# Source rows gathered during the counting and carried by the placing scatter; one list stage; one barrier between stages

### What is the reference?

```python
def _L0_gnn_ref(x, edge_index, pos, W, att):        # edge_index = stack([src, dst])
    h = (x @ W.T).reshape(n, heads, hid)            # 8 heads of 16
    row, col = (edge_index[0], edge_index[1])
    alpha = al[row] + ar[col]                       # al, ar: h against the two halves of att
    alpha = jnp.where(alpha >= 0, alpha, NEG_SLOPE * alpha)
    alpha = jnp.exp(alpha) * pos[col][:, None]
    rowsum = jax.ops.segment_sum(alpha, row, num_segments=n)
    inv = 1.0 / rowsum + 1e-16
    alpha = alpha * inv[row]
    out = jax.ops.segment_sum(alpha[:, :, None] * h[col], row, num_segments=n)
    return out.reshape(n, heads * hid)

x = _layernorm(x + _L0_gnn_ref(x, edge_index, node_vec, L0_gnn_W, L0_gnn_att), axis=-1)
```

### What was edited?

Beside the counting, GpSimd gathers `x[src]` for the edges in their given order into a ring of four blocks, and SyncE puts each block by in HBM. Beside the placing, SyncE takes the blocks back, ScalarE sets the four words behind each row, and the scatter of list 0 carries 132 words an edge instead of 4. The first attention reads its source rows from that table by plain loads, in order. It also divides after the transpose: the sums of the exponents are turned for one column a head, so the reciprocal covers 128x32. The two list stages become one, with list 0's words read out of the wide table. A stage clears the semaphores of the stage before it, so that one barrier remains. Three memsets move from VectorE to GpSimd, and the node values are loaded from ScalarE's queue.

```diff
@@ phase
-        nc.clear_and_free_semaphores(sems)
-        nc.all_engine_barrier()
+        k.turns.stage_over(nc, sems)
...
+    def stage_over(self, nc, sems):
+        if self.before:
+            nc.clear_and_free_semaphores(self.before)
+        self.just_cleared = [h.num for h in self.before]
+        self.before = sems
@@ sort_edges, SyncE
+            def put_rows_by(b):
+                sp.wait_ge(fetched[b % 4], (b // 4 + 1) * (16 * TB))
+                sp.dma_start(block_rows(k.source_rows, b), with_row[:, b % 4, :, 0:D]).then_inc(put_by[b % 4], 16)
+            def take_rows_back(b, s, turn):
+                if b >= 4:
+                    sp.wait_ge(sent[0][b % 2], ((b - 4) // 2 + 1) * (16 * TB))
+                sp.dma_start(with_row[:, s, :, 0:D], block_rows(k.source_rows, b)).then_inc(row_back[s], 16)
             def counting(b, s, turn):
                 beside(load_x, 0, False)(b, s, turn)
                 beside(store_x, 3, False)(b, s, turn)
+                if b >= 3:
+                    put_rows_by(b - 3)
             def placing(b, s, turn):
                 two_slots(load_keys)(b, s, turn)
+                take_rows_back(b, s, turn)
                 beside(load_x, 0, True)(b, s, turn)
                 beside(store_x, 3, True)(b, s, turn)
...
+            for b in range(EDGE_BLOCKS - 3, EDGE_BLOCKS):
+                put_rows_by(b)
+            for q in range(4):
+                sp.wait_ge(put_by[q], 16 * len(range(q, EDGE_BLOCKS, 4)))
             all_blocks(EDGE_BLOCKS, placing, 4)
@@ sort_edges, ScalarE, placing
+                    if j == 0:
+                        if b >= 4:
+                            act.wait_ge(sent[0][b % 2], ((b - 4) // 2 + 1) * (16 * TB))
+                        act.copy(with_row[:, b % 4, :, D:XR], k.payload[0][:, b * TB:b * TB + TB, :]).then_inc(words_in, 1)
@@ sort_edges, GpSimd
+            def fetch(b):
+                if b >= 4:
+                    pool.wait_ge(put_by[b % 4], b // 4 * 16)
+                pool.nop(nofuse=True)
+                for j in range(TB):
+                    t = b * TB + j
+                    pool.indirect_dma_start(out=with_row[:, b % 4, j, 0:D], out_offset=None, in_=x,
+                                            in_offset=bass.IndirectOffsetOnAxis(ap=k.at_key[0][:, t:t + 1], axis=0)).then_inc(fetched[b % 4], 16)
+            pool.wait_ge(source_known, 1)
+            for b in range(EDGE_BLOCKS):
+                fetch(b)
             def send(b, s, turn):
                 for w in BOTH:
                     pool.wait_ge(place_ready[w], b + 1)
+                    if w == 0:
+                        pool.wait_ge(row_back[b % 4], b // 4 * 16 + 16)
+                        pool.wait_ge(words_in, b + 1)
...
+                        what = with_row[:, b % 4, j, :] if w == 0 else k.payload[w][:, b * TB + j, :]
-                                                in_=k.payload[w][:, b * TB + j, :], in_offset=None).then_inc(sent[w][s], 16)
+                                                in_=what, in_offset=None).then_inc(sent[w][s], 16)
@@ sorted_lists (one call for both lists)
+        def load_window(eng, h):
+            rows = k.sorted_words[0]
+            of = slice(h * HALF * P, (h + 1) * HALF * P)
+            eng.dma_start(window[:, h, 1:P + 1, :], rows[1 + of.start:1 + of.stop, :].rearrange("(t p) w -> t p w", p=P)).then_inc(loaded[0], 16)
+            eng.dma_start(window[:, h, 0, :], rows[of, :].rearrange("(t p) w -> t p w", p=P)[:, 0, :]).then_inc(loaded[0], 16)
+            eng.dma_start(window[:, h, P + 1, :], rows[2 + of.start:2 + of.stop, :].rearrange("(t p) w -> t p w", p=P)[:, P - 1, :]).then_inc(loaded[0], 16)
...
+            load_window(sp, 0)
...
+            load_window(act, 1)
@@ attend_layer0, GpSimd and SyncE
-                for j in range(TB):
-                    t = b * TB + j
-                    pool.indirect_dma_start(out=xs_rows[:, b % RING, j * D:(j + 1) * D], out_offset=None, in_=x,
-                                            in_offset=bass.IndirectOffsetOnAxis(ap=k.at_key[0][:, t:t + 1], axis=0)).then_inc(rows_in[b % RING], 16)
+            def load_xs(b):
+                if b >= RING:
+                    sp.wait_ge(v_done, b - RING + 1)
+                sp.dma_start(xs_rows[:, b % RING, :].rearrange("p (j c) -> p j c", j=TB),
+                             k.sorted_dram[0][1 + b * BLK:1 + (b + 1) * BLK, 0:D].rearrange("(j p) c -> p j c", p=P)).then_inc(xs_in[b % RING], 16)
+            for b in range(4):
+                load_xs(b)
             sp.wait_ge(zeros_set, 1)
-            edge_steps([(0, load)])
+            for b in range(EDGE_BLOCKS):
+                load(b, b % 4, b // 4)
+                if b + 4 < EDGE_BLOCKS:
+                    load_xs(b + 4)
@@ attend_layer0, TensorE and VectorE
+                    pe.matmul(p_sum[:, j * HEADS:(j + 1) * HEADS], asum[:, s % 2, j * P:(j + 1) * P], first_of_head, start=True, stop=True)
...
+                dve.reciprocal(inv[:, :], p_sum).then_inc(inv_done, 1)
+                dve.scalar_tensor_tensor(by_head, inv[:, :].rearrange("p (g c) -> p g c", c=1).to_broadcast([P, TB * HEADS, HID]), 1e-16, by_head,
+                                         ALU.add, ALU.mult).then_inc(scaled, 1)
...
-                dve.reciprocal(inv[:, :], asum[:, s % 2, :]).then_inc(inv_done, 1)
-                dve.scalar_tensor_tensor(out[:, s % 2, :], inv[:, :], 1e-16, osum[:, s % 2, :], ALU.add, ALU.mult).then_inc(out_done, 1)
```

More of the change, by code:

```diff
@@ L42 @@
 XA = D + 4
+XR = D + 4
 LAST = NODE_BLOCKS - 1
@@ L50, with __init__, take, phase @@
     pass
+class Turns:
+    def __init__(self, nc):
+        self.nums = list(nc.free_semaphores)
+        self.taken = 0
+        self.before, self.just_cleared = [], []
+    def take(self, nc, name):
+        num = self.nums[self.taken % len(self.nums)]
+        self.taken += 1
+        assert num not in self.just_cleared
+        return nc.alloc_semaphore(name, num=num)
+    def stage_over(self, nc, sems):
[3 more added lines that the diff above has]
+        self.before = sems
 @contextmanager
-def phase(nc, title):
+def phase(nc, k, title):
     with ExitStack() as ctx:
@@ L65, in sem @@
         def sem(name):
-            sems.append(nc.alloc_semaphore(f"{title}_{name}"))
+            sems.append(k.turns.take(nc, f"{title}_{name}"))
             return sems[-1]
         yield sb, ps, sem
-        nc.clear_and_free_semaphores(sems)
-        nc.all_engine_barrier()
+        k.turns.stage_over(nc, sems)
 def run_blocks(eng, blocks, body, unroll=2):
@@ L128, in setup @@
     R = len(k.vec_names)
-    with phase(nc, "setup") as (sb, ps, sem):
+    with phase(nc, k, "setup") as (sb, ps, sem):
         rc = sb("rc", [P, 2, P], I32)
@@ L292, in sort_edges @@
     BOTH = range(2)
-    with phase(nc, "sort") as (sb, ps, sem):
+    with phase(nc, k, "sort") as (sb, ps, sem):
         def pair(name, shape, dt=F32):
@@ L321, in sort_edges @@
         ranked, place_ready = two("ranked"), two("place_ready")
+        source_known, words_in = sem("source_known"), sem("words_in")
+        fetched, put_by, row_back = ([sem(f"{n}{q}") for q in range(4)] for n in ("fetched", "put_by", "row_back"))
         sent = [[sem(f"sent{w}{s}") for s in range(2)] for w in BOTH]
-        cleared, nv_in, nv_kept = sem("cleared"), sem("nv_in"), sem("nv_kept")
+        cleared, nv_clear, nv_in, nv_kept = sem("cleared"), sem("nv_clear"), sem("nv_in"), sem("nv_kept")
         x_in, stored = ([sem(f"{n}{q}") for q in range(4)] for n in ("x_in", "stored"))
@@ L607, in _ @@
         def _(pool):
+            pool.memset(nv[:, :], 0.0).then_inc(nv_clear, 1)
+            pool.memset(xv[:, :, :].rearrange("p q (j c) -> p q j c", c=XA)[:, :, :, D:XA], 0.0).then_inc(cleared, 1)
+            pool.memset(tail[:, :], 0.0).then_inc(cleared, 1)
+            def fetch(b):
[9 more added lines that the diff above has]
+                fetch(b)
             def send(b, s, turn):
@@ L621, in sort_edges, with sorted_lists, pair @@
         block.__exit__(None, None, None)
-def sorted_lists(nc, k, which):
-    table = k.sorted_dram[which]
-    with phase(nc, f"lists{which}") as (sb, ps, sem):
-        words = sb("words", [HALF, 3, 2, P, 4])
[L630 to L635, removed]
+def sorted_lists(nc, k):
+    BOTH = range(2)
+    with phase(nc, k, "lists") as (sb, ps, sem):
+        def pair(name, shape):
+            return [sb(f"{name}{w}", shape) for w in BOTH]
+        words = sb("words", [HALF, 3, 2, P, 4])
+        window = sb("window", [HALF, 2, P + 2, 4])
+        key, key_before, key_behind = ((window[:, :, i:i + P, 0], words[:, (1, 0, 2)[i], :, :, 0]) for i in (1, 0, 2))
+        other, edge_weight = words[:, 0, :, :, 1], words[:, 0, :, :, 2]
+        same, is_end, diff = (pair(n, [HALF, 2, P]) for n in ("same", "is_end", "diff"))
+        weight = sb("weight", [HALF, 2, P])
+        idx = pair("idx", [HALF, 3, 2, P])
```

(181 more changed lines are left out.)

37 lines of the change are left out of this document (15 added, 22 removed).

### What did one profiled run look like?

The page is one execution under the profiler, slowest core; times in us unless marked ns, Lnnn a source line. Parts: engine busy times, 40 slices in busy tenths (PEclk is TensorE's granted clock), DMA queues, the critical chain, the costliest instruction groups (busy, mean ns, idle before and its releaser), DMA issues. The chain is left out here.

```text
span 6365.5 us, 84629 instructions
## 1 busy us (share of the span) xinstructions
PE 4288.2 (67%) x17991; PEld 2603.1 (41%) x17991; DVE 4265.6 (67%) x12951; ACT 2959.8 (46%) x6470; POOL 4201.4 (66%) x4624
## 2 busy tenths in 40 slices
PE   4688734444788788655888869999766566645520
PEld 1244323332555455333555544444444344434410
DVE  7999967777444566697888858888622244445568
ACT  3466624444343344476333338888633233322247
POOL 0077757777777777533777756666577777777766
PEclk7699967777899899899999989999888788888975
DMA  4455456554777788798222212222366588878889
GB/s 131 155 134 129 126 186 180 169 180 121 208 208 208 248 281 278 263 370 306 89 88 86 87 61 98 102 102 101 117 181 181 158 271 253 254 258 300 302 282 335
DMA packets 839329, 1206.87 MB, mean 190 GB/s; under 512 B 126937, under 2 KB 433128, under 8 KB 838932
## 3 DMA queue, kind: packets, MB, share of 16 engines
q1 hardware_dynamic: 712768, 955.48, 46.7%
q0 software_dynamic: 122304, 245.49, 12.9%
q10 hardware_dynamic: 3910, 1.98, 0.1%
HBM read 750.91 MB, written 452.10 MB: 189 GB/s over the span
## 5 line engine op out<-in xcount | busy, mean ns | idle before, releaser
L613 POOL DMA_INDIRECT sorted<-payload,sort_place x392 | 382.3, 975 | 418.6 <-DVE sort_place L508 304.8
L1042 POOL DMA_INDIRECT sage_rows<-pair,at_other x392 | 390.5, 996 | 143.4 <-issue 115.8
L1141 PE MATMUL sage_p_m<-sage_ut,all_w 128*128 128x512 f32 x588 | 369.9, 715 | 151.2 <-DVE sage_ot L1252 147.2
L1050 POOL DMA_INDIRECT pair<-sage_y,at_pair x392 | 391.1, 998 | 119.4 <-issue 117.6
L1176 ACT ACTIVATE sage_ut<-sage_p_t 128x512 f32<-128x512 f32 x294 | 177.1, 602 | 518.3 <-PE sage_p_t L1127 512.3
L1930 PE MATMUL ffn_p_h<-ffn_xt,Wf 128*128 128x512 f32 x784 | 403.3, 597 | 3.0 <-ACT ffn_xt L1960 3.0
L1938 PE MATMUL ffn_p_f<-ffn_hidden,Wf 128*128 128x512 f32 x784 | 399.8, 592 | 0.0
L1252 DVE TENSOR_SCALAR sage_ot<-sage_p_m,vec 128x512 f32<-128x512 f32 x196 | 146.3, 747 | 339.8 <-PE sage_p_m L1141 337.2
L1967 ACT ACTIVATE ffn_hidden<-ffn_p_h,vec 128x512 f32<-128x512 f32 x392 | 268.4, 685 | 143.7 <-PE ffn_p_h L1930 143.7
L1240 DVE SCALAR_TENSOR_TENSOR conv_prod<-conv_p_m,vec,conv_gate 128x512 f32<-128x512 f32 x196 | 146.9, 750 | 257.7 <-ACT conv_gate L1182 143.1
L1842 POOL TENSOR_TENSOR ffn_rstd<-ffn_shifted,neg_half 128x4 f32<-128x4 f32 x294 | 297.1, 1010 | 23.1
(11 more groups left out here) (320 smaller groups left out, 14486.1 us busy)
## 6 DMA issues: line engine op xcount, KB each, us to landing
sage_a<-pair SPq DMA_DIRECT2D x196, 512.0 KB
pair<-layer_zeros SPq DMA_DIRECT2D x98, 512.0 KB
conv_a<-pair SPq DMA_DIRECT2D x98, 512.0 KB
pair<-sage_yo SPq DMA_DIRECT2D x196, 256.0 KB
sage_same<-same SPq DMA_DIRECT2D x147, 256.0 KB
rows_with_vec<-sort_xv SPq DMA_DIRECT2D x97, 264.0 KB, 3.4
x<-sort_xn SPq DMA_DIRECT2D x98, 256.0 KB, 3.2
sort_key_row<-keys SPq DMA_DIRECT2D x98, 256.0 KB
```

Source lines behind the costliest of these rows:

```text
L613: pool.indirect_dma_start(out=k.sorted_dram[w][:, :], out_offset=bass.IndirectOffsetOnAxis(ap=place[w][:, s, j:j + 1], axis=0), in_=k.payl ...
L1042: pool.indirect_dma_start(out=rows[:, b % RING, j * W:(j + 1) * W], out_offset=None, in_=source[0:NPAD, :], in_offset=bass.IndirectOffsetO ...
L1050: pool.indirect_dma_start(out=ends[:, :], out_offset=bass.IndirectOffsetOnAxis(ap=at_ends[:, t:t + 1], axis=0), in_=y[:, b % 4, j * D:(j + ...
L1141: pe.matmul(p_m[0][:, :], k.W[f"fc{node[1]}1"] if gated else node[1], ut[:, q % 4, :], start=True, stop=True).then_inc(m0_done, 1)
```

### How long did it take before?

| | |
|---|---|
| device time, median of 3 | 6360.39 us |
| the profiled execution: its time, its span | 6367.25 us, 6365.5 us |
| PE, DVE, ACT, POOL busy | 67%, 67%, 46%, 66% of the span |
| queue q1: packets, share of 16 engines | 712768, 46.7% |
| first load of node rows in the counting | 42.57 us |
| first scatter of the placing | 300.35 us |
| first load of the first list stage, first work on it | 813.13, 818.92 us |
| first load of the second list stage, first work on it | 826.56, 832.71 us |
| last work of the second list stage | 847.14 us |
| first gather of the first attention | 848.91 us |
| last scatter of the first attention, first gather of the next stage | 1591.11, 1605.31 us |

### What happened to the run time?

Run time stayed within half a per cent, down by 0.35%.

The kernel after the change takes 6337.72 us (median of 6 runs, 6333.43 to 6345.8) against 6360.06 us before (6 runs): a ratio of 0.9965, with a 95% interval of 0.9955 to 0.9975. It is faster by 22 us, or 0.35%, where 172 us were forecast, and lies outside the range.

The account below looks back on a forecast made before the run. GpSimd was taken to bound the first attention before and after the change. The terms -247 + 25 + 55 + 5 + 10 - 20 gave -172 us, so 6188 us, range 6090 to 6275.

Parts of the forecast that it names:

- 222 us expected in the stage: First attention: net gain forecast, 247 us from four fewer indirect transfers a block, less 25 us for DMA contention.
- so GpSimd still bounds: First attention: with eight transfers (10.1 us a block) and VectorE without its 3.33 us reciprocal, GpSimd sets the pace; 247 us gained.
- DMA contention, 25 us: First attention: 25 us given back, as DMA share rises from 0.56 to about 0.85 and zero writes share the row loads' queue.
- The forecast's slow case: Counting at 9 us a step (+200), list words 70 us more, attention DMA-bound at 13 us a block (-105): 6525 us; slower 0.05.
- The counting, +55: Counting: added gathers and put-by writes lengthen its loop through memory by 1 us a step, plus a few where placing begins.
- the placing, +5: Placing: it keeps eight scatters a block and was forecast to take 5 us more.
- the lists, +10: Merged list stages: one set of loads and transposes saved, but list 0 read as scattered 16-byte words (up to 105 us); +10 net.
- the barriers, -20: Between stages: fewer barriers were forecast to save 20 us.
- issue alone: Counting: issuing the 196 moved gathers takes 245 us against 242 us there, so by issue time they fit.

### Why was the prediction wrong?

**The main cause.** The forecast took the attention from 15.1 us a block to 10.1, since GpSimd would issue eight indirect transfers instead of twelve and stay the bound. The first half is so: the transfers are gone, and what is left takes 0.96 to 0.98 us each. The second half failed. A loop of two engines, hidden before behind GpSimd's 15.1 us, came up at 13.7 us a block. In it TensorE waits for VectorE's scan of the block before, which sums the exponents (5.0 us idle), then makes the node-value products, which overwrite what that scan reads, and the two products for z, the scores of the edges; VectorE waits for z (4.4 us idle) and goes through its work up to the next scan. GpSimd waited 202 us for rows that this loop finished late. Of 222 us expected in the stage, 53 came. With nothing but the products for z issued ahead of the waiting ones, the kernel took 6180.94 us, 157 us less than the kernel after the change: GpSimd's eight transfers are then the bound, at 10.2 us a block, and the stage is 211 us shorter than before. That is the proof of the cause. The step that failed is "so GpSimd still bounds", which was argued from VectorE's busy time and not from what waits for what; the loop was a term that the sum did not have. That this kernel comes within 8 us of the 6188 forecast is partly luck, as the smaller terms were off in both directions (below).

**What the gaps name, and what could be read before.** The Trainium skill, page Perfetto Trace Analysis, section "Optimization Strategy", says to look at the gaps on the engine one works for and to find the semaphore and the instruction that end them. The trace agrees: the 5.0 us gap on TensorE ends on the scan each time, and that wait named the edit that gave 157 us. The loop could be read before the change, too, in the first blocks of the old attention, whose rows had been gathered ahead:

```profile
896.30 1.27 DVE L948 TENSOR_TENSOR_SCAN layer_asum<-layer_same,layer_asum,layer_p_nv 128x512 f32<-128x512 f32 x1
...
897.62 1.67 PE L856 MATMUL layer_p_nv<-ident,layer_xd_rows 128*128 128x128 f32 x8 [4.09 <-DVE layer_asum L948]
...
900.79 1.38 PE L863 MATMUL layer_p_z<-layer_xd,all_w 128*128 128x512 f32 x2
...
902.63 0.68 DVE L969 TENSOR_SCALAR layer_small<-layer_p_z 128x512 f32<-128x512 f32 x1
...
907.54 1.27 DVE L948 TENSOR_TENSOR_SCAN layer_asum<-layer_same,layer_asum,layer_p_nv 128x512 f32<-128x512 f32 x1
```

From the end of the scan (897.57) to the end of the second product for z (902.17) it is 4.6 us, and from VectorE's first use of z (902.63) to the end of the next scan (908.81) 6.2 us. So the way around is some 10.8 us by these rows (an estimate), more than 10.1, and the small reciprocal and the scaling that the change puts into it add 1.1 us. In the kernel after the change the two stretches are 5.5 and 8.1 us. The period of these blocks themselves, 11.2 to 11.8 us, does not show the loop: VectorE was busy 22.0 of the 23.0 us from 884.52 to 907.54.

**The reciprocal was priced as a gain.** The forecast held that VectorE with its 3.33 us reciprocal would be the next bound, and that without it nothing but GpSimd would be. With TensorE's products in the order that the change left, the reciprocal lay where VectorE would wait for z; its successor, eight small matmuls and a scaling behind the transpose, stands inside the loop. With the division put back where it was, all else kept, the kernel took 6242.34 us, 95 us less than the kernel after the change. So in that order this part of the change, by itself, costs 95 us. Yet the forecast was right on VectorE: in that kernel it was busy 378 of 400 us, at 11.7 us a block, close to its own bound. With the products for z issued first it is busy 321 of 400 us, 8.2 us a block; the long division would add 3.0 us to that (3.33 and 0.69 us for 0.36 and 0.70), which makes 11.2 us, above GpSimd's 10.2. By this estimate the small reciprocal pays once the loop is cut; no run put the two edits together. (VectorE's 541 us before are 11.0 us for each of 49 blocks, and not 11.4.)

**DMA contention, 25 us.** With the products for z issued first, the same transfers ran at a DMA share of 0.75 and 237 GB/s, against 0.60 and 184 GB/s in the kernel after the change, and GpSimd's issues took 12 to 16 ns more each than before the change, 0.1 us a block. So contention was put too high for this stage. The forecast's slow case had the attention at 13 us a block, bound by DMA; the block did come out at 13.7 us, but the loop held it there.

**The counting, +55 (1 us a step and a few at its end); the placing, +5; the lists, +10; the barriers, -20.** Measured are +30, +3, -3 and some -6 us; the last is a difference over 4760 us, within the spread of the runs. The first scatter of the placing comes 30 us later, in two halves: the histogram is finished 14 us later, and the seam from there to the first scatter takes 16 us more (34 against 18), since loads of the placing queue behind stores that wait for the last gathers. The loop of loads and stores lengthened far less than the 1 us a step assumed: from the second block's statistics to the histogram it took 247.7 us against 231.7, a third of a microsecond a step. The seam cost more than the few us allowed, as issue alone did not fit beside the counting: the gathers took 275 us instead of 245, 1.09 us each in the mean against 0.96 in the old place. Why they take longer stays open. DMA traffic alone does not explain it: the share was 0.75 in the counting, and at 0.75 in the attention with z first the gathers kept to 0.96 us. What the trace shows is that 60 of the 61 gathers over 1.1 us lie for more than 0.7 us beside the compares with which VectorE builds its one-hot columns, and 13 of the other 135 do; but in the placing, beside the same compares, all but 3 of 392 scatters stayed under 1.1 us, and no run tested it. The gap from the attention's last scatter to the next stage's first gather is 12.9 us in both kernels (1591.11 to 1604.02 us before), so there the second barrier had cost nothing that its removal gives back.

**The clock.** In the kernel after, the products for z ran at the lower level (1046 ns each); before, where the transposes of the rows came first in the same burst, the second of them took 603 ns in the mean (1000 to 1400 us). With TensorE's 5.0 us wait filled by products that nobody reads, the granted clock was 1.00 instead of 0.75, and the kernel took 6215.06 us, 123 us less than the kernel after the change. The Trainium skill, page TensorE: Matmul & The Clock Gate, section "HAM oscillation — how this bites in real kernels", describes a kernel whose bursts of matmuls each start at the lower clock because of the wait ahead of them; the run with the filled wait shows that here.

### What carries over to other kernels?

Before the bounding engine is relieved, follow one block of the others around: who waits for whom, and how long is the longest chain of waits and work back to the same instruction in the next block. Where that chain is longer than the next engine's busy time, it is the next bound. On one engine, an instruction that waits for a buffer should stand behind those that need not wait. Work that lies in a wait is free as long as the wait is there, so moving it to a cheaper place can cost time if the new place is on the loop, and can pay again once the loop is cut.

### What did the runs show of the hardware?

That more work on TensorE made the kernel faster by 123 us was not expected in that size: with its 5.0 us of idle time in each block filled, all products of the burst ran at the higher level (592 against 1046 ns for 128x512).

Reading list 0 as 25,088 words of 16 bytes, 528 bytes apart, took some 20 us beside the plain loads of list 1 (issued from 845 us, used at 867.6). In its second half it kept the DMA engines nine tenths busy at 27 GB/s, as the traffic from 845 to 868 us shows, in 40 slices:

```profile
DMA  0044889999999999999999999999999999943300
GB/s 0 7 57 142 338 299 267 242 172 219 258 137 35 35 38 35 28 27 27 27 27 27 27 27 27 27 27 27 27 27 27 28 27 27 19 8 75 103 0 0
```
